# The state-space stage: one layout of 96 columns, no GpSimd arithmetic, half-row matmuls in accumulated pairs

**Profile.** How to read it: one execution, slowest core, us unless ns; L and a number is a source line. 1 busy time by engine, 2 the same in 40 slices (tenths; PEclk the granted TensorE clock), 3 DMA queues, 4 the chain that set the end, 5 groups by cost and what they waited for, 6 DMA issues and landing times. The chain is left out here.

```text
span 206.1 us, 3348 instructions; the slowest of 8 cores (201.1 to 206.1 us)
## 1 busy us (share of the span) xinstructions
PE 128.7 (62%) x1209; PEld 77.3 (37%) x1212; DVE 140.8 (68%) x286; ACT 109.6 (53%) x209; POOL 91.1 (44%) x163
## 2 busy tenths in 40 slices
PE   0000000000306786999088999999999999999993
PEld 0000000000306775677044655645443335536562
DVE  3997999394998465586079855967451795997711
ACT  4862336040015242779188547878496383899240
POOL 0780789899999934000011210111000055887910
PEclk9999999999999999998668888888888888888887
DMA  6101004994000008994752333333790000000002
GB/s 124 45 0 26 14 2 75 194 302 182 0 3 3 3 0 205 300 308 146 160 151 48 104 106 103 106 102 103 224 238 6 0 2 0 0 3 2 36 17 76
DMA packets 8865, 18.12 MB, mean 88 GB/s; under 512 B 2064, under 2 KB 5200, under 8 KB 8464
## 3 DMA queue, kind: packets, MB, share of 16 engines
q1 hardware_dynamic: 7696, 13.71, 25.0%
q10 hardware_dynamic: 1152, 4.19, 7.1%
HBM read 15.99 MB, written 1.47 MB: 85 GB/s over the span
## 5 line engine op out<-in xcount | busy, mean ns | idle before, releaser
L598 PE MATMUL psK<-ssm_w,ssm_v 128*32 128x16 f32 x384 | 9.1, 226 | 61.7 <-DVE ssm_w L559 61.7
L1098 DVE TENSOR_REDUCE mx<-psP 128x2 f32<-128x512 f32 (+2 forms) x40 | 23.5, 606 | 14.7 <-PE psP L922 8.7
L598 PEld LDWEIGHTS psK<-ssm_w,ssm_v 128*32 128x32 f32 x384 | 8.8, 166 | 62.0 <-issue 54.8
L1165 POOL CAST mh<-mx 128x8 bf16<-128x8 f32 x8 | 1.5, 189 | 56.6 <-DVE mx L1098 56.6
L1065 ACT ACTIVATE prob<-psS 128x512 f32<-128x512 f32 x32 | 18.8, 602 | 10.9 <-PE psS L952 10.7
L1201 ACT ACTIVATE w_signs<-w_stage 128x1024 bf16<-128x1024 f32 x16 | 16.8, 1053 | 8.0 <-PEq L666 4.8
L1207 ACT ACTIVATE w_stage<-w_stage 128x1024 f32<-128x1024 f32 x16 | 16.9, 1059 | 0.3
L821 PE MATMUL psP<-sb_wo,att 128*128 128x512 f32 (+1 forms) x32 | 14.1, 712 | 0.0
L299 ACT ACTIVATE ssm_phw<-ssm_phw 128x768 f32<-128x768 f32 x4 | 3.6, 890 | 19.2 <-DVE ssm_phw L552 19.2
L237 POOL TENSOR_SCALAR ssm_phw<-ssm_both,consts 128x192 f32<-128x192 f32 x16 | 12.0, 749 | 1.3
L1482 POOL TENSOR_SCALAR scales<-ln_mv 128x1 f32<-128x1 f32 x3 | 0.9, 285 | 24.1 <-DVE ln_mv L1323 23.9
(11 more groups left out here) (203 smaller groups left out, 379.3 us busy)
## 6 DMA issues: line engine op xcount, KB each, us to landing
w_stage<-in_w SPq DMA_DIRECT2D x8, 512.0 KB, 9.8
w_stage<-in_w ACTq DMA_DIRECT2D x8, 512.0 KB, 4.0
sb_wq<-in_wq SPq DMA_DIRECT2D x1, 1024.0 KB, 9.7
sb_wo<-in_wo SPq DMA_DIRECT2D x1, 1024.0 KB, 13.9
b_rows<-in_b SPq DMA_DIRECT2D x1, 1024.0 KB, 6.9
rope<-in_rope SPq DMA_DIRECT2D x1, 640.0 KB, 7.4
q_rows<-rope_parts SPq DMA_DIRECT2D x4, 160.0 KB, 4.5
heads_q<-q_rows SPq DMA_DIRECT2D x2, 320.0 KB, 6.0
```

The lines of the kernel that those rows point to most:

```text
L598: mm = nc.tensor.matmul(psK[i][j * STEP:(j + 1) * STEP, r, :], V[:, :, x], W[:, :, x], start=True, stop=True)
L1098: done(nc.vector.tensor_reduce(to, of, AX.X, ALU.max, negate=True), n)
```

**Old kernel.**

| what | value |
|---|---|
| time, median of 2 runs (low to high) | 208.13 us (207.9 to 208.37) |
| time of the profiled execution; its span | 207.88 us; 206.1 us |
| first VectorE instruction of the stage | 3.26 us |
| VectorE / GpSimd busy in 0 to 62 us | 49.84 / 47.51 us |
| ScalarE / TensorE busy in 0 to 62 us | 21.31 / 2.29 us |
| last token product ends; projection's first matmul that reads data starts | 70.82 us; 79.45 us |
| TensorE granted clock 62 to 80, 80 to 95, 95 to 120, 120 to 150, 150 to 206 us | 1.00, 0.95, 0.73, 0.81, 0.81 |

**Task.**

```python
def tok(log_dt, B, inv_A_real, A_imag, C):        # H=192 tokens, N=64 modes, L=512
    dt = exp(log_dt); A = -exp(inv_A_real) + 1j * A_imag
    dtA = A * dt[:, None]
    C = (B * C) * (exp(dtA) - 1.0) / A
    V = exp(dtA[:, :, None] * arange(512))
    return 2.0 * einsum('chn,hnl->chl', C, V).real   # 192 x 512
h = concat([tok(...C=x), txt])                    # 320 x 512
h = h + attention(layernorm(h), Wq, Wk, Wv, Wo)   # 32 heads, rope, causal
h = h + ffn(layernorm(h), w1, b1, w2, b2)         # sign weights, 8-bit steps, gelu
```

**Modification.** All tables stay in the layout of 128 rows (64 modes x two token halves) and 96 columns; the spreads by DMA and the lane inputs go. Cosine and sine are now separate tables from the same wrapped turns (cosine as a sine of a quarter minus the absolute value). The coefficient is multiplied in as a complex number, without Arctan; W's two ends are made from products A and B of nine block phases by sum and difference. GpSimd does only its fills, now at the start; ScalarE makes all magnitudes. A token's product is now two matmuls over 64 rows, accumulated, and W is handed over in three units of 3, 2 and 1 sixths. The later loads (rope, attention weights) are issued at the start instead of behind the spreads.

```diff
@@ sync
             sp.dma_start(raw[:, 0:3, :], ssm_in[:, 0:3, :]).then_inc(s_raw, 16)
-            sp.dma_start(lanes[:, :, :], lanes_in).then_inc(s_lanes, 16)
             sp.dma_start(raw[:, 3:7, :], ssm_in[:, 3:7, :]).then_inc(s_coefs, 16)
             env["loads_early"](sp)
-            sp.wait_ge(s_turns, 1)
-            both_lanes(sp, both[:, 0, :], turns, s_spread)
...
-            both_lanes(sp, coef, second, s_cspread)
             env["loads_late"](sp)
@@ gpsimd: only two constants, then
             heads.fill(pool)
             env["numbers"].fill(pool)
@@ scalar
+            go(S["EX"], raw[:, 0:2, :], ACT.Exp).then_inc(s_ex, 1)
+            magnitudes_v(range(EARLY))
+            for j, c in enumerate(CHV):
+                act.wait_ge(s_xv, j + 1)
+                go(rv[:, c, :], fv[:, 1, c, :], ACT.Copy, bias=ROUND).then_inc(s_rv, 1)
...
+            act.wait_ge(s_av, 2)
+            go(fv[:, 0], fv[:, 0], ACT.Sin, scale=-TWO_PI, bias=plus).then_inc(s_sv, 1)
+            go(fv[:, 1], fv[:, 1], ACT.Sin, scale=-TWO_PI).then_inc(s_sv, 1)
+            act.wait_ge(s_aw, 1)
+            go(fw[:, 2], fw[:, 0], ACT.Sin, scale=TWO_PI, bias=minus).then_inc(s_sw, 1)
+            go(fw[:, 1], fw[:, 1], ACT.Sin, scale=-TWO_PI).then_inc(s_sw, 1)
+            go(fw[:, 0], fw[:, 0], ACT.Sin, scale=-TWO_PI, bias=plus).then_inc(s_sw, 1)
+            magnitudes_v(range(EARLY, STEP))
+            for e in range(BLOCKS):
+                c = BLOCKS // 2 + e if e < BLOCKS // 2 else BLOCKS - 1 - e
+                go(magw[:, e, :], S["ARA"], ACT.Exp, scale=float(STEP * c)).then_inc(s_magw, 1)
@@ vector (the small operations ahead are left out)
+            for c in CHV:
+                nc.vector.tensor_tensor(fv[:, 1, c, :], spread(turns[:, :], 1, steps), spread(ramp[:, c], 2, TAB), ALU.mult).then_inc(s_xv, 1)
+            nc.vector.tensor_tensor(fw[:, 1], spread(blocks[:, :], 1, NW), spread(ramp[:, 0:NW], 2, TAB), ALU.mult).then_inc(s_xw, 1)
+            for j, c in enumerate(CHV):
+                wrap(fv[:, 1, c, :], rv[:, c, :], s_wv)
+                size(fv[:, 0, c, :], fv[:, 1, c, :], s_av)
+            wrap(fw[:, 1], rw[:, :, :], s_ww)
+            size(fw[:, 0], fw[:, 1], s_aw)
...
+            for n in (COS, SIN):
+                nc.vector.tensor_tensor(V[:, n, near, :], fv[:, n, 0:HALF, :], magv[:, near, :], ALU.mult).then_inc(s_v, 1)
+            tt(flat(A[:, :, :, :]), flat(fw[:, 0:2]), by(0), ALU.mult)
+            products = tt(flat(B[:, :, :, :]), flat(fw[:, 1:3]), by(1), ALU.mult)
+            nc.vector.tensor_tensor(V[:, COS, far, :], fv[:, COS, 1:NV, :], magv[:, far, :], ALU.mult).then_inc(s_v, 1)
+            nc.vector.scalar_tensor_tensor(out=V[:, SIN, far, :], in0=fv[:, SIN, 1:NV, :], scalar=-1.0, in1=magv[:, far, :], op0=ALU.mult, op1=ALU.mult).then_inc(s_v, 1)
+            for u0, u1 in W_UNITS:                     # ((0, 3), (3, 5), (5, 6))
+                h = slice(u0 * PART, u1 * PART)
+                tt(W[:, :, up, h], A[:, :, 0:NW - 1, h], B[:, :, 0:NW - 1, h], ALU.subtract)
+                last = tt(W[:, :, down, h], A[:, :, 1:NW, h], B[:, :, 1:NW, h], ALU.add)
+                nc.vector.scalar_tensor_tensor(out=W[:, SIN, up, h], in0=W[:, SIN, up, h], scalar=-1.0, in1=magw[:, up, h], op0=ALU.mult, op1=ALU.mult).then_inc(s_w, 1)
+                nc.vector.tensor_tensor(W[:, COS, :, h], W[:, COS, :, h], magw[:, :, h], ALU.mult).then_inc(s_w, 1)
+                nc.vector.tensor_tensor(W[:, SIN, down, h], W[:, SIN, down, h], magw[:, down, h], ALU.mult).then_inc(s_w, 1)
@@ tensor
-            for i in range(PARTS):
-                pe.wait_ge(s_w, i + 1)
-                for r in range(PART):
-                    for j in range(GROUPS):
-                        x = (i * GROUPS + j) * PART + r
-                        mm = nc.tensor.matmul(psK[i][j * STEP:(j + 1) * STEP, r, :], V[:, :, x], W[:, :, x], start=True, stop=True)
+            for n, (u0, u1) in enumerate(W_UNITS):
+                pe.wait_ge(s_w, 3 * (n + 1))
+                for t in range(2):
+                    for u in range(u0, u1):
+                        for r in range(PART):
+                            h = u * PART + r
+                            rows, (i, j) = slice(t * NS, (t + 1) * NS), divmod(t * HALF_GROUPS + u, GROUPS)
+                            for part in range(2):
+                                mm = nc.tensor.matmul(psK[i][j * STEP:(j + 1) * STEP, r, :], V[rows, part, :, h], W[rows, part, :, h],
+                                                      start=(part == 0), stop=(part == 1))
```

More of the change, by code:

```diff
@@ L139, in lay_out, with state_space @@
     return maps
[L142 removed]
+MAGNITUDE = 0x7FFFFFFF
+def state_space(nc, env, ssm_in, X, heads):
     with ExitStack() as ctx:
@@ L148, in state_space @@
         raw = sb("ssm_raw", [P, 7, TAB])
[L149 to L153, removed]
@@ L154, in state_space @@
-        S = {n: small[:, j, :] for j, n in enumerate(names)}
-        power = sb("ssm_power", [P, TAB], I32)
[L156 to L169, removed]
+        LD, AI, BR, BI, C = raw[:, 0, :], raw[:, 2, :], raw[:, 3, :], raw[:, 4, :], raw[:, 5:7, :]
@@ new lines, in state_space @@
+        single = ("WHOLE", "REST", "POLY", "dt", "WP", "K1", "T0", "ARA", "AR", "E1", "TH", "EM", "RA2", "AI2", "D2", "RD",
+                  "K16", "U16", "R16", "K32", "R32", "X17", "R17", "PHI", "SH")
+        pairs = ("EX", "PM", "PX", "CB", "NM", "NX", "M", "G", "TRI", "RR", "FF", "AA", "EMX", "SHX", "TS", "PQ", "QX", "Q")
+        small, wide = sb("ssm_small", [P, len(single), TAB]), sb("ssm_pairs", [P, len(pairs), 2, TAB])
+        S = {n: small[:, j, :] for j, n in enumerate(single)} | {n: wide[:, j] for j, n in enumerate(pairs)}
@@ new lines, in state_space @@
+        RA = S["EX"][:, 1, :]
+        power = sb("ssm_power", [P, TAB], I32)
+        turned = sb("ssm_turned", [P, 4, TAB])
+        quarters = sb("ssm_quarters", [P, 2])
+        turns, blocks = sb("ssm_turns", [P, TAB]), sb("ssm_block_turns", [P, TAB])
+        NV, NW = HALF + 1, BLOCKS // 2 + 1
+        CHV = (slice(0, HALF // 2 + 1), slice(HALF // 2 + 1, NV))
+        fv, fw = sb("ssm_fv", [P, 2, NV, TAB]), sb("ssm_fw", [P, 3, NW, TAB])
+        rv, rw = sb("ssm_rv", [P, NV, TAB]), sb("ssm_rw", [P, NW, TAB])
@@ L197, in side_of_v @@
[L197 to L201, removed]
+        s_raw, s_coefs, s_quarter, s_dve = sem("s_ssm_rates_in"), sem("s_ssm_coefs_in"), sem("s_quarter"), sem("s_ssm_dve")
+        s_ex, s_rate, s_arate, s_exp, s_turns, s_blocks = (sem(n) for n in ("s_decay", "s_rate", "s_log_decay", "s_small_exp", "s_turns", "s_block_turns"))
@@ L203, in tokens_out @@
+        HALF_GROUPS = TAB // PART
+        W_UNITS = ((0, 3), (3, 5), (5, 6))
+        K_ORDER = (0, 2, 1, 3)
+        CLOCK, EARLY = 2, 20
+        ramp = consts[:, RAMP:RAMP + NV]
+        block = ctx.enter_context(nc.Block())
         def tokens_out(b):
@@ L223, in _ @@
         def _(pool):
[L224 to L252, removed]
+            nc.gpsimd.memset(quarters[:, 0:1], TWO_PI / 4).then_inc(s_quarter, 1)
+            nc.gpsimd.memset(quarters[:, 1:2], -TWO_PI / 4).then_inc(s_quarter, 1)
+            pool.wait_ge(s_quarter, 2)
             heads.fill(pool)
@@ L257, in _ @@
         def _(act):
+            go = nc.scalar.activation
+            plus, minus = quarters[:, 0:1], quarters[:, 1:2]
             act.wait_ge(s_raw, 16)
[L259 to L267, removed]
@@ L268, in _ @@
-            act.wait_ge(s_arate, 1)
[L269 to L273, removed]
-            nc.scalar.activation(S["SH"], turns[:, :], ACT.Sin, scale=TWO_PI / 2).then_inc(s_sine, 1)
@@ L275, in _ @@
-            nc.scalar.activation(S["S1"], turns[:, :], ACT.Sin, scale=TWO_PI).then_inc(s_sine, 1)
-            def rounding_v(j):
-                c = CHV[j]
-                act.wait_ge(s_phv, sum(k < c.stop for k in BY_DVE))
-                act.wait_ge(s_phvp, sum(k < c.stop for k in BY_POOL))
-                nc.scalar.activation(rounded_v[j], phv[:, c, :], ACT.Copy, bias=ROUND).then_inc(s_rnv, 1)
-            rounding_v(0)
-            act.wait_ge(s_ratio, 1)
-            nc.scalar.activation(S["AT"], S["T"], ACT.Arctan).then_inc(s_at, 1)
@@ L297, in sines @@
-            def sines(i):
-                act.wait_ge(s_wrw, i + 1)
-                nc.scalar.activation(phw[:, :, part[i]], phw[:, :, part[i]], ACT.Sin, scale=-TWO_PI).then_inc(s_sinw, 1)
-            rounding(0)
-            rounding(1)
-            sines(0)
-            sines(1)
-            for i in range(2, PARTS):
-                rounding(i)
-                sines(i)
-            for i in (0, 2):
-                act.wait_ge(s_kmm, i + 1)
+            go(S["EX"], raw[:, 0:2, :], ACT.Exp).then_inc(s_ex, 1)
@@ new lines, in _, with magnitudes_v @@
+            act.wait_ge(s_rate, 1)
+            def magnitudes_v(steps):
+                for e in steps:
+                    a = HALF + e if e < HALF else STEP - 1 - e
```

(269 more changed lines are left out.)

137 lines of the change are left out of this document (49 added, 88 removed).

**Outcome.** Slower: a run takes 9.1% more time than it did.

| | before | after |
|---|---|---|
| time, median of 2 runs | 208.13 us | 226.69 us |
| ratio, with its 95% interval | | 1.0905 (1.0873 to 1.0938) |
| profiled execution; its span | 207.88 us; 206.1 us | span 224.7 us |
| first token product starts | 54.8 us | 47.39 us |
| last token product ends | 70.82 us | 89.02 us |

The kernel became 18.6 us slower. All of it lies ahead of the end of the token products, which comes 18.2 us later; what follows takes as long as before. The first product starts 7.4 us earlier than before, and the products then take 41.6 us.

The account below looks back on a forecast made before the run. TensorE was to end the stage: W's first unit near 39.5 us plus 18.3 us of matmuls gives 57.8 us, against 70.8 us before. That is 13 us less, so 195 us was predicted, range 189 to 200 us.

Parts of the forecast that it names:

- The sum: Stage up to the last token product: W's first unit at 39.5 us plus 18.3 us of matmuls, ending at 57.8 us.
- at the same 48 ns they need 18.3 us: Token products on TensorE: 384 matmuls instead of 192, each at the earlier kernel's 48 ns, take 18.3 us.
- The second term: VectorE's table work ahead of the products: starts at 3.3 us, first unit of W ready near 39.5 us.
- The strongest way to the other side: Token products: both accumulated matmuls of a pair wait for the one before, 85 instead of 48 ns; 14 us more, 209 us.
- the hope that they come through faster: Token products: if 64 rows pass faster than 128, the gain is up to 22 us, VectorE being the wall.
- the 22 us: Whole kernel: the largest gain claimed, if matmuls over 64 rows come through faster than over 128.
- the 13 us forecast: Whole kernel: the gain claimed from token products ending at 57.8 us against 70.8 us, later stages moving forward unchanged.

**Why the prediction was wrong.**

The forecast was 195 us and faster; it was 226.69 us against 208.13 us, slower. The sum placed the end of the token products at 57.8 us; it came at 89.02 us, 31.2 us later. Two terms were wrong, and they make up all of it.

**The main cause: the price of a matmul, taken over from another order.** The step that failed was "at the same 48 ns they need 18.3 us" for 384 matmuls. They took 41.63 us, 108 ns each. In the kernel before, successive tokens went to three column groups of the array in turn; the change runs 16 tokens, 32 matmuls, into one group before it takes the next, always on the same 64 rows, so each one goes to the very part of the array that the one before it used. The granted clock was 1.00 during the products of both kernels, so the clock had no part in it. That this order is the cause was shown from both sides. Put alone into the kernel before, it raised a part of 48 tokens from 2.29 to 5.96 us and the cores' median span from 194.5 to 203.3 us. Taking the column groups in turn again, with nothing else altered in the changed kernel, brought the products from 41.6 to 24.3 us and the time to 1.0084 (1.0012 to 1.0157) of the kernel before. With the token halves in turn instead, rows 0 to 63 and 64 to 127, the products took 21.97 us. The price error is 41.6 - 18.3 = 23.3 us of the 31.2 us. I had read 48 ns off the old rows as the price of a matmul, and it was the price of one whose neighbours use another part of the array.

The starts of the single records show what the order does within TensorE; each record has a weight load and a matmul. In the kernel before, mostly three loads start one after the other and then three matmuls, and 74% of the loads start ahead of the matmul that precedes them. With the columns in runs, in the old kernel and in the changed one, loads and matmuls alternate inside a run: a load starts 15 ns after the matmul ahead of it has started, and its own matmul 42 to 50 ns after that. So a load runs ahead when it goes to another part of the array, and waits for the matmul before it to start when it goes to the same one. The result tile isn't the cause: at the one place where only the tile changed, and neither rows nor columns, in the run with all 128 rows, the pitch stayed at 57 ns a record, while a change of rows or columns brought seven starts together within 0.203 us instead of 0.399 us. What in TensorE makes the load wait isn't seen. The Trainium skill, in "TensorE: Matmul & The Clock Gate", section "The mechanism", says that a weight load overlaps with matmuls in flight only when its row group differs. The 21.97 us with halves in turn agree; the kernel before, whose matmuls all use the same 128 rows and yet go at 24 ns a record with the columns in turn against 62 ns in runs, shows that other columns do as well; here the measurement decides.

**The second term: VectorE was to have the first unit of W ready near 39.5 us; it was 47.39 us, 7.9 us later.** The change moves GpSimd's fills from 60 us, where they ran beside two-input operations unharmed, to the start, where VectorE's chain begins with one-input TENSOR_SCALARs. The first took 1.12 us and the next two together 8.81 us, instead of 0.2 us each, and they ended as the fills ended. With the fills put behind V, in the kernel with the better order, they took 0.21 and 0.46 us, and the first product started at 37.88 us: 9.5 us. The prediction counted only GpSimd's arithmetic as a rival of VectorE and took the fills to be free, because in the rows of before they were: the 0.97 us for 768 columns that it calls the price alone was measured at 62.70 us, beside a fill. Without the fills VectorE was ready 1.6 us earlier than the estimate of 39.5 us. The Trainium skill, in "SBUF — State Buffer", section "Who interferes with whom", says this of it: VectorE's copies and TENSOR_SCALARs in their two-port mode exclude any GpSimd instruction, two-input operations only one that reads SBUF. The traces agree: the two-input product kept 0.95 us beside the fills, while in the kernel before the same shape took 6.33 us beside GpSimd's multiplications. A two-input operation of 96 columns behind the three blocked ones also lasted 4.26 us, but it ended with the one ahead of it; since one of 128 columns took 0.29 us beside the moved fills, it most likely waited only for that one.

**The strongest way to the other side had the right place and the wrong cause.** It had the accumulated pairs wait for each other at 85 ns, a price that no row gave, and cost 14 us. Without any accumulation the products took 41.63 us, exactly as with it. With 128 rows instead of 64 they took 41.82 us, so the half rows weren't it either, and the hope that they come through faster had nothing to it. Its sum was off besides: the 22 us stand for products at half the price behind 39.5 us, and TensorE, not VectorE, would still have ended the stage then.

**What held.** TensorE ends the stage, not VectorE; VectorE without GpSimd runs at its undisturbed prices; ScalarE's work fits behind; the stages after X shift as they are, 135.7 us after the last product against 135.3 us before. With both faults undone the changed stage gains: the products end at 62.2 us against 70.8 us, and the cores' median span is 187.3 us against 195.0 us. That is still less than the 13 us forecast, because the last sixth of W has one column group only and keeps its 106 ns a matmul, the two sixths before it have two groups, and even three groups in turn cost 52 ns instead of 48.

**What to carry to other kernels.**

The cost of a small matmul read from a trace belongs to the order it ran in: before taking it over, compare which rows and output columns neighbouring matmuls use, and when a loop nest is rewritten, keep the index that changes the part of the array innermost. Work moved off the critical path is free only beside the operations that it ran beside when it was measured; in these runs filling memory from GpSimd was free beside VectorE's two-input operations of 128 to 768 columns, and cost 9.5 us beside its one-input ones.

**What I had not expected of the hardware.**

Fills that only write 32 or 64 partitions stopped VectorE's one-input operations wholly: two of 96 columns took 8.81 us, the length of two fills (8.79 us), while the ones after them took 0.2 us. The TENSOR_SCALAR over 864 columns took 0.61 us where the SCALAR_TENSOR_TENSOR over as many took 1.05 us, so it is the faster kind that is stopped. In runs on one column group, a matmul over 64 rows and one over 128 rows cost the same, 41.63 and 41.82 us for 384 of them. And writing another result tile doesn't help a matmul that goes to the same rows and columns as the one before it.
